# Attention stacks through DRAM: parts stored once in a permuted head order, and repeated by the loads

## The diff under test

The columns of the query and key weights (with the biases and rotary tables) are permuted on the host, so that the projection leaves, for each group of four heads, channel e of the four heads on neighbouring partitions. In DRAM the parts then lie as [part][channel row][512], and four heads of a group side by side, 4 KB, are one partition's contents in a stack. q and k parts are stored once each. A load of a stack becomes three for q and three for k, 24 partitions each: the three q loads read the same rows, and each k load repeats one part three times. The order of rows within the stack is another one, the same for q and k. The 48 loads of 8x8 weights for L1, and GpSimd's clearing of the matrix that holds them, become one load of a matrix built on the host.

```diff
+ROWS, LOADS = HD * PARTS, 2 * PARTS
...
+HEAD_ORDER = [g * GH * HD + j * HD + e for g in range(NG) for e in range(HD) for j in range(GH)]
+GROUP_ORDER = [g * HD + e for e in range(HD) for g in range(NG)]
...
-        LD_1 = 16 * (4 + 3 * H)
+        LD_1 = 16 * 5
...
-        scr_q = nc.dram_tensor("scr_q", [H * STACK * T], BF16, kind="Internal").ap().tensor
-        scr_k = nc.dram_tensor("scr_k", [H * STACK * T], BF16, kind="Internal").ap().tensor
+        scr_q = nc.dram_tensor("scr_q", [PARTS * P * T], BF16, kind="Internal").ap().tensor
+        scr_k = nc.dram_tensor("scr_k", [PARTS * P * T], BF16, kind="Internal").ap().tensor
...
-            sp.wait_ge(pool_const, 1)
-            for i, n in enumerate(("l1_wq", "l1_wk", "l1_wv")):
-                for h in range(H):
-                    sp.dma_start(WQKV1[h * HD:(h + 1) * HD, i, h * HD:(h + 1) * HD], d[n]).then_inc(ld_1, 16)
+            sp.dma_start(WQKV1[:, :, :], d["l1_wqkv"]).then_inc(ld_1, 16)
             def later_loads(n):
...
-                    at_least(sp, stack_landed[g], B * 32)
+                    at_least(sp, stack_landed[g], B * 16 * LOADS)
-                for j in range(PARTS):
-                    sp.dma_start(bass.AP(tensor=scr_q, offset=j * T, ap=[[9 * T, P], [3 * T, 3], [1, T]]),
-                                 PQ[:, :, :]).then_inc(q_stored, 16)
+                sp.dma_start(bass.AP(tensor=scr_q, offset=0, ap=[[T, P], [P * T, PARTS], [1, T]]),
+                             PQ[:, :, :]).then_inc(q_stored, 16)
             def store_k(L, b):
-                for i in range(PARTS):
-                    sp.dma_start(bass.AP(tensor=scr_k, offset=3 * i * T, ap=[[9 * T, nk], [T, 3], [1, T]]),
-                                 PK[0:nk, :, :]).then_inc(k_stored, 16)
+                sp.dma_start(bass.AP(tensor=scr_k, offset=0, ap=[[T, nk], [nk * T, PARTS], [1, T]]),
+                             PK[0:nk, :, :]).then_inc(k_stored, 16)
             def free_stack(L, b, g):
...
             def load_q(L, b, g):
-                sp.wait_ge(q_stored, 16 * PARTS * (b + NB * L + 1))
-                sp.dma_start(QS[0:STACK, g * GH:(g + 1) * GH, :],
-                             bass.AP(tensor=scr_q, offset=g * GH * STACK * T, ap=[[T, STACK], [STACK * T, GH], [1, T]])
-                             ).then_inc(stack_landed[g], 16)
+                sp.wait_ge(q_stored, 16 * (b + NB * L + 1))
+                for j in range(PARTS):
+                    sp.dma_start(QS[j * ROWS:(j + 1) * ROWS, g * GH:(g + 1) * GH, :],
+                                 bass.AP(tensor=scr_q, offset=g * GH * HD * T, ap=[[P * T, PARTS], [GH * T, HD], [1, GH * T]])
+                                 ).then_inc(stack_landed[g], 16)
             def load_k(L, b, g):
-                sp.wait_ge(k_stored, 16 * PARTS * (b + NB * L + 1))
-                n = GH if LAYERS[L]["kv"] == H else 1
-                sp.dma_start(KS[0:STACK, g * n:(g + 1) * n, :],
-                             bass.AP(tensor=scr_k, offset=g * n * STACK * T, ap=[[T, STACK], [STACK * T, n], [1, T]])
-                             ).then_inc(stack_landed[g], 16)
+                sp.wait_ge(k_stored, 16 * (b + NB * L + 1))
+                n, nk = (GH, P) if LAYERS[L]["kv"] == H else (1, NG * HD)
+                at = g * GH * HD * T if LAYERS[L]["kv"] == H else g * T
+                for j in range(PARTS):
+                    sp.dma_start(KS[j * ROWS:(j + 1) * ROWS, g * n:(g + 1) * n, :],
+                                 bass.AP(tensor=scr_k, offset=j * nk * T + at, ap=[[0, PARTS], [GH * T, HD], [1, n * T]])
+                                 ).then_inc(stack_landed[g], 16)
             def load_stack(L, b, g):
...
-            g.memset(WQKV1[:, :, :], 0.0).then_inc(pool_const, 1)
-            g.memset(XTP[:, :, 0:1], 0.0)
+            g.memset(XTP[:, :, 0:1], 0.0).then_inc(pool_const, 1)
...
             def stored(i, B):
-                at_least(act, k_stored if i else q_stored, 16 * PARTS * B)
+                at_least(act, k_stored if i else q_stored, 16 * B)
             def m_out(L, b, g):
...
-                    pe.wait_ge(stack_landed[g], (b + NB * L + 1) * 32)
+                    pe.wait_ge(stack_landed[g], (b + NB * L + 1) * 16 * LOADS)
...
+    bq, bk = a["L3_attn_bq"].reshape(-1)[HEAD_ORDER], a["L3_attn_bk"].reshape(-1)[GROUP_ORDER]
-         "l1_out": a["L1_attn_W_out"].T, "l2_q": l2q, "l2_qs": l2q[:, _swap(P, True)], "l2_k": l2k,
-         "l2_ks": l2k[:, _swap(P, True)], "l2_v": a["L2_attn_wv"].T, "l2_o": a["L2_attn_wo"].T,
-         "g_q": gq, "g_qs": gq[:, _swap(P, False)], "g_k": gk, "g_ks": gk[:, _swap(32, False)], "g_v": gv,
-         "g_o": a["L2_ffn_wo"].T, "l3_q": a["L3_attn_Wq"], "l3_k": a["L3_attn_Wk"], "l3_v": a["L3_attn_Wv"],
+         "l1_out": a["L1_attn_W_out"].T, "l2_q": l2q[:, HEAD_ORDER], "l2_qs": l2q[:, _swap(P, True)][:, HEAD_ORDER], "l2_k": l2k[:, HEAD_ORDER],
+         "l2_ks": l2k[:, _swap(P, True)][:, HEAD_ORDER], "l2_v": a["L2_attn_wv"].T, "l2_o": a["L2_attn_wo"].T,
+         "g_q": gq[:, HEAD_ORDER], "g_qs": gq[:, _swap(P, False)][:, HEAD_ORDER], "g_k": gk[:, GROUP_ORDER],
+         "g_ks": gk[:, _swap(32, False)][:, GROUP_ORDER], "g_v": gv,
+         "g_o": a["L2_ffn_wo"].T, "l3_q": a["L3_attn_Wq"][:, HEAD_ORDER], "l3_k": a["L3_attn_Wk"][:, GROUP_ORDER], "l3_v": a["L3_attn_Wv"],
...
-            "ln1_w": a["L2_ffn_ln1_w"], "ln2_w": a["L2_ffn_ln2_w"], "bq": a["L3_attn_bq"], "bk": a["L3_attn_bk"],
+            "ln1_w": a["L2_ffn_ln1_w"], "ln2_w": a["L2_ffn_ln2_w"], "bq": bq, "bk": bk,
...
-    for n, k in (("l1_wq", "L1_attn_Wq"), ("l1_wk", "L1_attn_Wk"), ("l1_wv", "L1_attn_Wv")):
-        arrays[n] = c(a[k].T)
+    wqkv = np.zeros((P, 3, P), np.float32)
+    for i, k in enumerate(("L1_attn_Wq", "L1_attn_Wk", "L1_attn_Wv")):
+        for h in range(H):
+            wqkv[h * HD:(h + 1) * HD, i, h * HD:(h + 1) * HD] = a[k].T
+    wqkv[:, 0:2, :] = wqkv[:, 0:2, HEAD_ORDER]
+    arrays["l1_wqkv"] = wqkv
-    arrays["tables"] = c(np.stack([_rotary(True), _rotary(False)]))
+    arrays["tables"] = c(np.stack([_rotary(True), _rotary(False)])[:, :, HEAD_ORDER, :])
```

## The program it belongs to

```python
# for each layer in (L1 attention, L2 attention, L2 grouped-query attention, L3 ALiBi attention)
q = x @ Wq      # 16 heads of 8 channels (L1: one 8x8 matrix for every head)
k = x @ Wk      # 16 heads; 4 key/value heads in the L2 GQA and L3 layers
v = x @ Wv
# both L2 layers rotate q and k (RoPE); L3 adds slopes[h] * position
s = scale * q @ k.T          # causal but for L1
o = softmax(s) @ v
x = norm(x + o @ Wo)
```

## The kernel as it stood

| what | before |
|---|---|
| time, median of 3 runs (lowest, highest) | 1230.2 us (1226.92, 1230.88) |
| the profiled execution: its own time, its span | 1229.28 us, 1227.4 us |
| mean granted TensorE clock | 0.955 of full speed |
| TensorE matmul busy | 1063.6 us, 87% |
| VectorE busy | 842.2 us, 69% |
| ScalarE busy | 674.5 us, 55% |
| GpSimd busy | 403.7 us, 33% |
| DMA: queue of SyncE's transfers | 91.91 MB in 83584 packets, 24.5% of 16 engines |
| DMA packets in all, HBM read / written | 100054; 55.20 MB / 50.33 MB |
| scr_q stores; scr_k stores | 48 of 384 KB; 24 of 384 KB and 24 of 96 KB |
| QS loads; KS loads | 64 of 288 KB; 32 of 288 KB and 32 of 72 KB |
| L1 weight loads (l1_wq, l1_wk, l1_wv) | 48, issued from 11.17 to 27.36 us |

### Its profile

One profiled execution on the slowest core, in us unless ns is written; L12 is line 12 of the kernel. 1 busy time (PEld: TensorE's weight loads), 2 busy tenths in 40 slices (PEclk: granted clock), 3 DMA queues, 4 the chain that ended last, 5 costly groups with the idle time before them and its releaser, 6 DMA issues.

```text
span 1227.4 us, 24542 instructions
## 1 busy us (share of the span) xinstructions
PE 1063.6 (87%) x7640; PEld 548.9 (45%) x7640; DVE 842.2 (69%) x2519; ACT 674.5 (55%) x1313; POOL 403.7 (33%) x675
## 2 busy tenths in 40 slices
PE   3468998998889987889999999999989688999886
PEld 1313232322256654444545545554556344555455
DVE  5976878688545557677778787776334667768756
ACT  2207767765755433546666666666556155666553
POOL 5612242222423533442323322324245324322111
PEclk8769999999999999989999999999999689999999
DMA  7145444451022342314322512210234321221001
GB/s 192 41 116 169 140 148 146 126 171 34 28 61 68 100 142 64 126 50 137 117 61 86 178 39 87 75 52 28 79 94 118 88 78 44 85 76 39 2 1 35
DMA packets 100054, 108.03 MB, mean 88 GB/s; under 512 B 10722, under 2 KB 86850, under 8 KB 99688
## 3 DMA queue, kind: packets, MB, share of 16 engines
q1 hardware_dynamic: 83584, 91.91, 24.5%
q0 software_dynamic: 4160, 8.53, 2.6%
q10 hardware_dynamic: 12184, 6.04, 1.6%
HBM read 55.20 MB, written 50.33 MB: 86 GB/s over the span
## 4 chain that ended last, share of the span: by engine, by line
PE 52%; DVE 14%; issue 13%; ACT 6%; POOL 6%; DMA 5%; DVEq 3%; SPq 1%; POOLq 1%; ACTq 0%
PE bank L2345 11%; PE bank L2330 10%; PE bank L2314 7%; DVE M L1755 4%; PE bank L2290 3%; PE bank L2580 3%; PE bank L2554 3%; DVE masked_scores L1752 2%; PE bank L2332 2%; POOL SHARED L1163 2%; PE bank L2558 2%; DMA scr_k<-PK 2%; ACT PT L1350 2%; PE bank L2565 1%; PE bank L2161 1%
## 5 line engine op out<-in xcount | busy, mean ns | idle before, releaser
L1350 ACT ACTIVATE PT<-bank 128x512 f32<-128x512 f32 (+1 forms) x784 | 425.8, 568 | 295.1 <-PE bank L2332 209.5
L2314 PE MATMUL bank<-KS,QS 125*128 125x512 bf16 (+3 forms) x1024 | 314.4, 335 | 41.7 <-DVE M L1752 17.0
L1755 DVE TENSOR_REDUCE M<-bank 128x1 f32<-128x512 f32 (+2 forms) x400 | 260.3, 685 | 91.9 <-PE bank L2314 48.1
L2330 PE MATMUL bank<-QS,KS 128*128 128x512 bf16 (+3 forms) x1024 | 305.4, 326 | 19.3 <-ACT PT L1350 11.0
L1752 DVE CUSTOM_DVE_ANT_0 masked_scores<-bank,maskw 128x384 bf16<-128x384 f32 (+1 forms) x384 | 229.6, 622 | 83.9 <-PE bank L2314 74.5
L2345 PE MATMUL bank<-PT,VA 128*32 128x512 f32 (+3 forms) x2048 | 215.2, 493 | 1.4 <-ACT PT L1350 1.0
L2330 PEld LDWEIGHTS bank<-QS,KS 128*128 128x128 bf16 x1024 | 100.0, 99 | 219.4 <-ACT PT L1350 144.4
L2314 PEld LDWEIGHTS bank<-KS,QS 125*128 125x128 bf16 x1024 | 101.1, 99 | 127.5 <-DVE M L1755 43.1
L2332 PE MATMUL bank<-identb,maskw 128*128 128x128 bf16 x768 | 149.0, 221 | 0.0
L1031 POOL CAST MS<-M 128x16 bf16<-128x16 f32 x64 | 13.4, 210 | 279.9 <-DVE M L1755 279.9
L864 POOL TENSOR_TENSOR RSTD<-MS,neg_half 128x4 f32<-128x4 f32 x40 | 42.2, 1056 | 168.4 <-DVE MS L1528 86.7
(11 more groups left out here) (309 smaller groups left out, 1539.1 us busy)
## 6 DMA issues: line engine op xcount, KB each, us to landing
scr_q<-PQ SPq DMA_DIRECT2D x48, 384.0 KB, 3.4
QS<-scr_q SPq DMA_DIRECT2D x64, 288.0 KB
scr_k<-PK SPq DMA_DIRECT2D x24, 384.0 KB, 4.4
KS<-scr_k SPq DMA_DIRECT2D x32, 288.0 KB
slots_x<-XSB SPq DMA_DIRECT2D x32, 256.0 KB, 2.8
XSB<-slots_x SPq DMA_DIRECT2D x92, 64.0 KB
slots_y<-YSB ACTq DMA_DIRECT2D x20, 256.0 KB, 2.4
MW<-in_m_w SPq DMA_DIRECT2D x9, 392.0 KB
```

The source lines that it names most:

```text
L1350: a.activation(PT[kt % 2][:, js[0]:js[-1] + 1, q0:T], tiles(bank[st_bank(L, g, i)][:, 0:w * len(js)], len(js)), ACT.Exp, scale=c["scale"]) ...
L1755: v.tensor_reduce(M[g % 2][:, t * GH + js[0]:t * GH + js[-1] + 1], tiles(src[:, 0:kl * len(js)], len(js)), AX_X, ALU.max, negate=True).the ...
L2314: r = mm(s, QS[0:ROWS_SHIFT, g * GH + j, t * P:(t + 1) * P], KS[0:ROWS_SHIFT, kv_slot(L, g, j), 0:kl], start=True, stop=not by_pe)
L2330: r = mm(s, KS[:, kv_slot(L, g, j), kt * P:(kt + 1) * P], QS[:, g * GH + j, T - w:T], start=True, stop=not causal)
```

## Forecast, written ahead of the run

TensorE was taken as the bound, 87% busy. About 4 us at the first round trip, 3 to 4 at three others and perhaps 1 from less DMA traffic gave 8 us off 1230.2: 1222 us, range 1213 to 1232.

## Measured

The edit cost 3.6% of the run time.

The changed kernel takes 1274.47 us (median of 8 runs, 1270.44 to 1278.04) where the kernel before takes 1230.54 us (median of 8, 1226.92 to 1232.5). The ratio is 1.036, 95% interval 1.034 to 1.0379: 44 us slower.

The account below looks back on a forecast made before the run.

Parts of the forecast that it names:

- What bounds the kernel: Whole kernel: TensorE bounds it, 87% busy; SyncE's queue and the DMA reach the end only where a stack arrives late.
- TensorE's 13 us of waits: TensorE idle at DRAM round trips: 8.0 us for the key load, 5.3 us for shift rows; near the gain's ceiling.
- other side: 64 units: up to four more loads, 1.3 us, ahead of shift rows, 24 partitions each; 10 to 12 us back, near 1234.
- Each landing 1.5 us shorter: Query and key stores of each round trip: a third of the bytes written, each landing 1.5 us shorter, minus 3.0.
- The sum: Per round trip: minus 1.2, minus 0.8, minus 3.0, plus 1.3, about 3.7 us; overall 8 us off 1230.2.
- Two issues of about 0.33 us more per load: SyncE's queue: each stack load gains two issues of about 0.33 us, plus 1.3 us per round trip.
- The gain of 8 us: Whole kernel: 4 us at the start, 3 to 4 at three later round trips, perhaps 1 from less DMA traffic.
- the estimate was 4: First attention unit's round trip, all on the path: 4 us saved at the start.
- The 48 small weight loads give nothing: Kernel start: the forty-eight small weight loads are issued by 27.4 us, long before attention, so removing them gives nothing.

## Review

### Why the prediction was wrong

The forecast was 1222 us, 8 us faster, range 1213 to 1232; the change measured 1274.47 us, 44 us slower.

**The main cause.** Each new load of a stack has a DRAM pattern that begins with a dimension of 3, so only 3 of the 16 DMA engines carry it. In the trace the loads run mostly at 66 to 87 GB/s with a busy share of 0.1 to 0.2, where the loads of before kept 0.7 to 0.8 of the engines busy at about 180 to 290 GB/s. Key stacks arrive late, and so do the key stores and the shift rows that queue behind loads on those three engines: TensorE's waits for key stacks and shift rows rose from 13.3 to 48.9 us. Exchanging the two outer loops of that pattern, so that it begins with 8, with the same bytes, the same six loads per unit and issues of nearly the same length, gave 1222.46 us; below this is called the kernel with 8 engines. It has 1920 packets more for its 384 loads, 5 for each. Giving the loads of the old kernel 3 engines each (each load of 72 rows split into one of 69 and one of 3), and nothing else of the change, gave 1314.71 us against 1228.73 us for the kernel before, run beside it. The Trainium skill, "DMA: Bandwidth & Descriptors", section "Rules for kernel authors", warns of this form: "an outermost dim of size c < 16 — e.g. a leading zero-stride broadcast of c copies — confines the whole DMA to at most c engines"; the changed key load is just that, and the measured share of 0.2 agrees.

**What bounds the kernel: right.** TensorE, with the DMA on the path only at the round trips through DRAM. But the prediction called TensorE's 13 us of waits near the ceiling of the gain, and let them grow by no more than 10 to 12 us on its other side; they grew by 35.6 us. A slower transfer made new waits where there had been none: the chain of before waits for the landing of shift rows at 4 places, that of the changed kernel at 13.

**"Each landing 1.5 us shorter", and a load that costs only its issues: the step that failed.** The sum counted bytes (a third is written), took 1.5 us off the landing of the query store and of the key store, and had no term for the rate at which the new loads run. The query store, which nothing precedes, did better: in the first block it landed 2.53 us after its issue, where the last of three took 4.71. The key store did not: 6.00 us where the last of three took 5.09, and a median of 5.7 us for 4.4 over all of 384 KB, since it queues behind query loads on three engines. The key load behind it took 4.99 us for 3.69, and in the second L2 block the shift rows took 3.88 us for 2.13. With 8 engines the key store took 3.1 us, 2 us less than the 5.09: the saving that the step counted is real, and a little larger, once the loads have more engines.

**"Two issues of about 0.33 us more per load": mis-sized, and not the cause of the loss.** A load's issue took 0.68 to 0.72 us, so those of a unit (four heads) went from about 0.73 to 4.2 us. The kernel with 8 engines keeps 4.0 us of it and is 6 to 8 us faster than before. What those issues still cost in it was not tried.

**The gain of 8 us: right in mechanism, where the engines are not the limit.** With 8 engines the kernel took 1222.46 us against 1228.73 us of before beside it, 6.3 us. TensorE starts the first scores at 66.85 us instead of 70.64, 3.8 us sooner (the estimate was 4); it then waited for the last of layer 0 and no longer for a transfer. The shift-row and key-load waits fell from 13.3 to 7.3 us. That the sum comes so near for this kernel is in part luck: in the first block the two stores, from first issue to landing, shrank by 6.4 us (from 6.03 and 6.02 to 2.55 and 3.14) where the sum had 5.0, and the issues of the loads grew by 3.3 us where it had 1.3.

**The other side: seen, but mis-sized and put down to the wrong thing.** The prediction named the extra issues and "only 24 partitions" per load, for 1234 us, which lay outside its own range of 1213 to 1232. Twenty-four partitions are harmless: the old kernel with three loads of 24 contiguous rows took 1230.74 us. What counts here is the outer dimension of the *source*, which the diff shows and the prediction did not weigh.

**The 48 small weight loads give nothing: not contradicted.** They are off the path in both traces, but were not tried alone.

### What to carry to other kernels

When a transfer's pattern is rewritten, look at the outermost dimension on both sides, not only at bytes, pieces and issue count: here [3, 8] and [8, 3] over the same rows were 52 us apart. In the trace the sign is a busy share that stays flat (0.2 here) and a low GB/s however much is queued, and other transfers on the same queue that land late; between two kernels with the same pieces, the number of packets differs by the engines. A wait that is small before a change is no ceiling for what the change can cost.

### What the runs showed of the hardware that was not expected

- Engines per load: a source beginning with 3, or 69 rows, ran at about 66 to 79 GB/s in all, which is 22 to 26 GB/s for each of three engines, with 4 KB and with 1 KB pieces alike. Behind loads with an outer dimension of 8 the tail shows a share of 0.5 and 185 to 209 GB/s, 23 to 26 GB/s for each of eight. The packets of SyncE's queue fit 12, 8 and 3 engines per load: 12 packets for each load that is added to the old kernel, 5 fewer per load with an outer dimension of 3 than of 8.
- Issue time follows the form and not the bytes. A load of 24 partitions took 0.38 us with contiguous rows, and 0.65 to 0.72 us from the pattern in two row loops, with 3 and with 8 engines; a load of three rows of 64 bytes took 0.27 us.
- A load can hold its issuer: in the old kernel with 3 engines per load, two issues took 4.74 and 4.92 us together, where the first two, with no load ahead of them, took 0.94 us. That it is the engines' full queues was not shown by itself.
- The mean granted clock was lower in the kernels in which TensorE waited more: 0.955 before, 0.954 with 8 engines, 0.938 in the changed kernel and 0.923 in the slowest one; the mean scores matmul took 335 ns before, 339 in the changed kernel and 343 in the slowest. In the slowest kernel, from 512 to 524 us, TensorE was busy for 4.9 of 12 us and the granted clock was 0.66.
